# Shared expert's weight pieces first, and the last batch's router and table spread over its tiles

## The chip, the cores and the metric

One Trainium2 chip, one core of it. The time of a kernel is the device time of one execution in microseconds (us); the median of several executions is given, with the lowest and the highest.

## The reference, cut to what matters

A transformer layer on x of 8 batches, 512 tokens, 256 channels, in fp32: adaptive layer norm, causal attention with 16 query heads on 4 key heads, then a second layer norm and a mixture of experts.

```python
h = _layernorm(x) * (1 + ca) + sa
x = x + ga * attention(h)
h = _layernorm(x) * (1 + cb) + sb
# ffn: 15 routed experts, 2 of them for each token, and one shared expert
probs = softmax(h @ gate_w.T); weights, indices = top_k(probs, 2)
for i in range(15):
    y = y + (silu(h @ w1[i].T) * (h @ w3[i].T) @ w2[i].T) * combine[:, i:i + 1]
z = silu(h @ sw1.T) * (h @ sw3.T) @ sw2.T
return x + gb * (y + z)
```

The inner width of each expert is 176. The outputs are compared in fp32.

## The kernel before, in words

Every fp32 product is made of three fp16 products: each operand is split into a high part (ScalarE casts) and a low part (VectorE or GpSimd subtracts), and `split_product` (L1333) multiplies hi by hi, hi by lo and lo by hi.

**Attention** goes batch by batch (`project_phase`, `attention`). The second layer norm (LN2), the router and the scatter of batch b run in the attention of batch b+1, so for the last batch (b = B-1 = 7) nothing is left that would hide them. They stand at the joint to the second phase.

**The experts** are worked on as 112 tiles of 128 tokens by `run_tiles` (L356): 32 shared tiles (n < NSH = 32), where every token goes through expert 15, then 80 routed tiles, whose tokens and expert come from a table that the kernel computes from the counts of the router. A step g runs four stages of four tiles, on each engine in program order (`stages`, L344): "t1" of tile g+3 (TensorE transposes x, ScalarE copies xT_hi, VectorE subtracts xT_lo), "up" of tile g+2 (six products, then silu and hh), "t2" of tile g+1 (transposes, aT_hi, aT_lo), and "dn" of tile g (six products and the result `ys`, L1305 or L1314). Ahead of each step every engine runs its `ahead(g)`, where pieces of the joint's work are put. A product "dn" may start when all results but the last two are taken from the banks of PSUM.

**What has to be done at the joint.** (a) The expert weights: w13 (two of 128 rows by two halves, 1408 KB each, pieces 0 to 3) and w2 (88 rows, two by two halves, 704 KB each, pieces 4 to 7). `stage_piece` (L436) loads one into one of three staging buffers, `weights_hi` (L790) casts it, `weights_lo` (L1168, VectorE) or `down_lo` (L631, POOL) and `own_lo` (L1175, VectorE, the shared expert's 256 columns of w2) make the low part. Pieces 0 and 1 are cast in the last batch's attention. (b) LN2 of batch 7: `residual` (L996), an add into xs (L1188), `statistics`, `inverse_std` on POOL (L516), `modulate_last` (L887). (c) Its router: `rows_transpose` (L1349), `rows_hi`, `rows_lo`, `logits` (L1508), `router_logits` to `router_idxs` (L1087 to L1155) and `count` (L1517). (d) Its scatter: 8 indirect stores on POOL (`scatter`, L566), and 16 stores of pad rows (L665). (e) The table: `table_columns` (L1208) and `table_rows` (L1239) on VectorE, with three transposes between (L1556). SyncE loads tile 32, the first routed one, only after the table, the pads and `batch_sent` (which `end_scatter` on POOL gives).

**Order around the joint.** SyncE (SP) first loads tiles 0 to 7, then pieces 5 and 6, the gates (1 MB), piece 7, stores hm_b of batch 7, then loads tiles 8 to 31, each when tile n-8 has been transposed. POOL adds each shared result to x (`shared_add`, L640) and VectorE writes result n only after add n-8; between two scatters or two pads stands one such add. TensorE, ScalarE and VectorE have in `ahead`: g = 0 row transposes and piece 7, g = 2 logits, g = 3 exponentials (another table of ScalarE's functions than silu, loaded before and back after), g = 4 and 5 the choice of experts, g = 6 counts, rows and indices, g = 7 table columns, g = 9 table rows.

The waits of "up" (the first) and of "dn" in the code of TensorE that the change touches:

```python
                        if n == 0:
                            pe.wait_ge(piece_lo_set, 4)
                        ...
                        if n == 0:
                            pe.wait_ge(own_lo_set, 2)
                        if n == NSH:
                            pe.wait_ge(down_lo_set, 4)
```

## Time and profile before

| | |
|---|---|
| median of 3 runs (lowest to highest) | 1449.62 us (1449.25 to 1450.09) |
| the profiled execution, its own time | 1449.13 us |
| its span in the trace | 1447.5 us |
| TensorE, VectorE, ScalarE, POOL busy | 1293.9, 1268.1, 807.2, 902.2 us |
| mean granted clock of TensorE | 0.959 |

The span is what the trace shows between the first and the last instruction; what the execution takes beyond it is outside of it. Busy times add up instructions; TensorE's clock is given as a share of its full 2.4 GHz. Times in rows count from the start of the span.

### The profile page before, as it was taken

How to read it: one execution, taken by the hardware profiler on the slowest of the kernel's cores; microseconds unless marked ns; L12 is line 12 of the kernel's file. 1: busy time of each engine (PE TensorE's matmuls, PEld its weight loads, DVE VectorE, ACT ScalarE, POOL GpSimd, SP SyncE). 2: the span in 40 equal slices, each digit the busy share in tenths (PEclk: the TensorE clock that was granted, in tenths of full speed). 3: DMA queues.
4: the chain of work that ended last, by engine and by line, in shares of the span. 5: the costliest groups of instructions: out<-in, count | busy, mean ns of one | idle time of the engine just before them, and what ended most of it. 6: DMA issues, size and time to landing. Idle time of an engine off the chain costs nothing. (4 is left out here: it accounts for less than half of the span.)

```text
span 1447.5 us, 29331 instructions
## 1 busy us (share of the span) xinstructions
PE 1293.9 (89%) x9791; PEld 908.8 (63%) x9791; DVE 1268.1 (88%) x2874; ACT 807.2 (56%) x2213; POOL 902.2 (62%) x1108
## 2 busy tenths in 40 slices
PE   2869999999999999999999999999998469999950
PEld 0337766766676677667666766776666348888840
DVE  5989889999989989999999999898986567999967
ACT  3248637843882596378438825963794544444420
POOL 0465458657856774786578557747864555556555
PEclk7899999999999999999999999999999789999985
DMA  6350131123104210411231043004132624344437
GB/s 244 102 145 17 30 81 38 34 71 94 47 1 107 70 35 20 116 42 34 60 103 45 5 101 76 27 16 118 45 122 73 189 63 123 104 126 129 127 120 255
DMA packets 78654, 121.30 MB, mean 84 GB/s; under 512 B 11711, under 2 KB 49730, under 8 KB 77388
## 3 DMA queue, kind: packets, MB, share of 16 engines
q1 hardware_dynamic: 66604, 96.18, 24.4%
q0 software_dynamic: 7680, 19.06, 3.9%
q10 hardware_dynamic: 4224, 4.19, 0.8%
q8 instruction: 82, 1.34, 0.4%
q14 instruction: 64, 0.52, 0.1%
HBM read 49.96 MB, written 29.57 MB: 55 GB/s over the span
## 5 line engine op out<-in xcount | busy, mean ns | idle before, releaser
L563 POOL TENSOR_TENSOR pr<-pr,rinv 128x512 f32<-128x512 f32 (+3 forms) x512 | 361.8, 737 | 155.0 <-DVE rinv L982 154.4
L553 POOL TENSOR_TENSOR rot<-rot,rt 128x512 f32<-128x512 f32 x160 | 208.8, 1310 | 206.3 <-DMA rt<-rot 205.2
L725 ACT ACTIVATE pr<-ps,negm 128x512 f32<-128x512 f32 (+3 forms) x512 | 266.0, 536 | 96.5 <-DVE negm L977 96.0
L977 DVE TENSOR_REDUCE negm<-ps 128x1 f32<-128x512 f32 (+3 forms) x512 | 221.8, 479 | 22.9 <-PE ps L1420 22.0
L711 ACT CAST qk_hi<-rot 128x512 f16<-128x512 f32 x160 | 99.2, 620 | 237.8 <-POOL rot L553 237.6
L988 DVE SCALAR_TENSOR_TENSOR pt_lo<-ps,pt_hi 128x512 f16<-128x512 f32 (+1 forms) x384 | 215.6, 590 | 4.1 <-ACT pt_hi L733 4.1
L959 DVE TENSOR_TENSOR rot<-ps,ropes 128x1024 f32<-128x1024 f32 x160 | 194.6, 1221 | 23.7 <-PE ps L1337 16.7
L733 ACT ACTIVATE pt_hi<-ps 128x512 f16<-128x512 f32 (+1 forms) x384 | 188.0, 533 | 19.0 <-PE ps L1439 14.8
L1439 PE MATMUL ps<-ident,pr 128*128 128x128 f32 x1280 | 171.2, 277 | 16.9 <-DVE pt_lo L988 14.9
L1439 PEld LDWEIGHTS ps<-ident,pr 128*128 128x128 f32 x1280 | 139.9, 142 | 33.1 <-DVE pt_lo L988 16.5
L1335 PE MATMUL ps<-qk_hi 128*128 128x512 f16 (+3 forms) x512 | 153.7, 300 | 7.2 <-ACT pr L725 7.2
L1335 PE MATMUL ps<-pt_hi,v_hi 128*128 128x512 f16 (+3 forms) x512 | 154.5, 302 | 4.7 <-DVE lg L1089 4.1
L1336 PE MATMUL ps<-pt_lo,v_hi 128*128 128x512 f16 (+3 forms) x512 | 154.5, 302 | 0.0
L964 DVE TENSOR_TENSOR qk_lo<-rot,qk_hi 128x512 f16<-128x512 f32 x160 | 151.7, 948 | 2.7 <-ACT qk_hi L711 2.7
L1336 PE MATMUL ps<-qk_lo,qk_hi 128*128 128x512 f16 (+3 forms) x512 | 153.3, 299 | 0.0
L1337 PE MATMUL ps<-qk_hi,qk_lo 128*128 128x512 f16 (+3 forms) x512 | 153.2, 299 | 0.0
L1337 PE MATMUL ps<-pt_hi,v_lo 128*128 128x512 f16 (+3 forms) x512 | 148.0, 302 | 0.0
L1336 PE MATMUL ps<-wo_lo,qk_hi 128*128 128x256 f16 x512 | 139.6, 273 | 0.0
L1335 PE MATMUL ps<-wo_hi,qk_hi 128*128 128x256 f16 x512 | 139.6, 273 | 0.0
L1337 PE MATMUL ps<-wo_hi,qk_lo 128*128 128x256 f16 x512 | 139.6, 273 | 0.0
L1335 PE MATMUL ps<-hT_hi,wqkv_hi 128*128 128x512 f16 x320 | 123.3, 385 | 12.2 <-DVE rot L959 10.7
L1336 PE MATMUL ps<-hT_lo,wqkv_hi 128*128 128x512 f16 x320 | 123.0, 384 | 0.0
(206 smaller groups left out, 3060.5 us busy)
## 6 DMA issues: line engine op xcount, KB each, us to landing
rt<-rot SPq DMA_DIRECT2D x320, 128.0 KB, 2.4
xt<-expert_in SPq DMA_DIRECT2D x80, 130.0 KB, 2.1
yk<-results SPq DMA_DIRECT2D x16, 512.0 KB, 6.6
stage<-w_t SPq DMA_DIRECT2D x4, 1408.0 KB
expert_in<-hm_b SPq DMA_DIRECT2D x8, 512.0 KB, 6.1
xt<-expert_in SPq DMA_DIRECT2D x32, 128.0 KB, 2.3
out<-yo ACTq DMA_DIRECT2D x8, 512.0 KB, 5.0
rows_b<-mod_rows SPq DMA_DIRECT2D x8, 384.0 KB, 3.8
```

The source lines that it names most:

```text
L553: nc.gpsimd.tensor_tensor(rt1[:, r, :], rt1[:, r, :], rt2[:, r, :], ALU.subtract).then_inc(qk_rotated, 1)
L563: last = nc.gpsimd.tensor_tensor(p, p, rinv[:, slot, i:i + 1].to_broadcast([128, w]), ALU.mult)
L725: nc.scalar.activation(pr[:, slot, P_AT[i]:P_AT[i] + w], ps[:, bank, col:col + w], ACT.Exp, bias=negm[:, slot, i:i + 1], accum_out=rsum[:, ...
L733: nc.scalar.activation(pt_hi[:, h % 2, at:at + w], ps[:, bank, 0:w], ACT.Copy, scale=PSCALE).then_inc(probs_t_hi, 1)
L959: nc.vector.tensor_tensor(rot[:, r, :, :], ps[:, chunk_bank(n), :].unsqueeze(1).to_broadcast([128, 2, S]), ropes[:, :, :], ALU.mult).then_ ...
L964: nc.vector.tensor_tensor(qk_lo[:, n, :], rt1[:, n % RSLOTS, :], qk_hi[:, n, :], ALU.subtract).then_inc(qk_lo_set, 1)
L977: nc.vector.tensor_reduce(negm[:, slot, i:i + 1], ps[:, bank, col:col + 128 * (i + 1)], AX.X, ALU.max, negate=True).then_inc(max_ready, 1)
L988: nc.vector.scalar_tensor_tensor(pt_lo[:, h % 2, at:at + w], ps[:, bank, 0:w], PSCALE, pt_hi[:, h % 2, at:at + w], ALU.mult, ALU.subtract) ...
L1335: nc.tensor.matmul(dst, a_hi, b_hi, start=first, stop=False, skip_group_check=True)
L1336: nc.tensor.matmul(dst, a_hi, b_lo, start=False, stop=False, skip_group_check=True)
L1337: return nc.tensor.matmul(dst, a_lo, b_hi, start=False, stop=last, skip_group_check=True)
L1439: last = nc.tensor.transpose(ps[:, bank, col + (i - j) * 128:col + (i - j + 1) * 128], pr[:, h % GRP, at:at + 128], ident[:, :])
```

## The change

- The order of w13's pieces turns: the half that holds the shared expert (h = 1) comes first, for both k. Tile 0's up product waits for two pieces, not four; pieces 2 and 5 are loaded before the last projections end, piece 6 after tiles 0 to 7, piece 3 before load 12, piece 7 before load 24.
- Pieces 6, 3 and 7 are cast in quarters on ScalarE in steps 9 to 12, 14 to 17 and 20 to 23; piece 3's low part is made in quarters on VectorE in steps 24 to 27.
- POOL makes the low parts of pieces 4 and 5 before `inverse_std`, that of piece 6 after shared add 9, and that of piece 7 after the pads.
- LN2's four tiles are modulated in steps -3 to 0; row transposes in steps 0 and 3, logits 6, exponentials 8, choice 9 and 10, marks 11 and 12, hot 13, counts 14, rows 15, indices 16, table 17 to 21, its transposes 22, its rows 23.
- The gates come in two loads (2 and 6 batches), between the loads of tiles 0 to 7, and VectorE waits for them at results 0 and 8.
- All of the router's and the table's PSUM use goes to bank 5; "t2" then has bank 4 alone, and waits for aT_lo of the tile before.

```diff
         P2 = [(w13_hi[:, k, h * PIECE:(h + 1) * PIECE], w13_lo[:, k, h * PIECE:(h + 1) * PIECE], 128, PIECE)
-              for k in range(KK) for h in range(2)]
+              for h in (1, 0) for k in range(KK)]
...
-        STAGE_OF = [0, 1, 0, 1, 2, 0, 1, 2]
+        STAGE_OF = [0, 1, 0, 1, 2, 1, 2, 2]
+        PARTS = 4
...
-            for n in (2, 3, 5, 6):
-                sp.wait_ge(piece_lo_set, {2: 1, 3: 2, 5: 3, 6: 4}[n])
-                if n == 5:
-                    sp.wait_ge(head_projected, B * NH)
-                    sp.wait_ge(shared_rows_stored, 16 * B)
-                    for r in range(UNR):
-                        load_shared(r)
-                stage_piece(n)
-            sp.dma_start(gates[:, :, :], mscr[:, 5 * D:6 * D].unsqueeze(0).to_broadcast([128, B, D])).then_inc(gates_loaded, 16)
+            sp.wait_ge(piece_lo_set, 1)
+            stage_piece(2)
+            sp.wait_ge(piece_lo_set, 2)
+            stage_piece(5)
+            sp.wait_ge(head_projected, B * NH)
+            sp.wait_ge(shared_rows_stored, 16 * B)
+            for r in range(UNR):
+                load_shared(r)
+                if r in (2, UNR - 1):
+                    of = slice(0, 2) if r == 2 else slice(2, B)
+                    sp.dma_start(gates[:, of, :], ...
             sp.wait_ge(down_lo_set, 1)
             sp.wait_ge(own_lo_set, 1)
-            stage_piece(7)
+            stage_piece(6)
...
             for n in range(UNR, NSH):
                 sp.wait_ge(tile_transposed, n - UNR + 1)
+                if n == 12:
+                    sp.wait_ge(down_lo_set, 2)
+                    sp.wait_ge(own_lo_set, 2)
+                    stage_piece(3)
+                if n == 24:
+                    sp.wait_ge(down_lo_set, 3)
+                    stage_piece(7)
...
             down_lo(4)
+            down_lo(5)
             inverse_std(2 * B - 1)
-            for n in range(5, len(P2)):
-                down_lo(n)
-            for n in range(5):
+            for n in range(10):
                 shared_add(n)
+            down_lo(6)
             begin_scatter(B - 1)
             for j in range(2 * TT):
                 scatter(j)
                 if j % 2:
-                    shared_add(5 + j // 2)
+                    shared_add(10 + j // 2)
...
                 if e % 2:
-                    shared_add(5 + TT + e // 2)
+                    shared_add(10 + TT + e // 2)
             end_scatter(B - 1)
-            for n in range(5 + TT + NE // 2, NSH):
+            down_lo(7)
+            for n in range(10 + TT + NE // 2, NSH):
                 shared_add(n)
...
-            for n in (2, 4, 3, 5):
+            for n in (4, 2, 5):
                 weights_hi(n)
+            def weights_hi_part(n, q):
+                hi, lo, p, w = P2[n]
+                c = slice(q * w // PARTS, (q + 1) * w // PARTS)
+                st = STAGE[STAGE_OF[n]][0:p, c]
+                act.wait_ge(piece_loaded[STAGE_OF[n]], STAGED[n])
+                if n < 2 * KK:
+                    nc.scalar.activation(hi[:, c], st, ACT.Copy, scale=WSCALE).then_inc(up_hi_set, 1)
+                else:
+                    nc.scalar.activation(st, st, ACT.Copy, scale=WSCALE).then_inc(piece_scaled, 1)
+                    act.wait_ge(piece_scaled, 2 + (n - 6) * PARTS + q + 1)
+                    nc.scalar.copy(hi[:, c], st).then_inc(piece_hi_set, 1)
             def ahead(g):
-                if g == -3:
-                    weights_hi(6)
-                if g == 0:
-                    for m in range(2):
-                        rows_hi(2 * B - 1, m)
-                    weights_hi(7)
-                if g == 3:
+                if g in (1, 4):
+                    rows_hi(2 * B - 1, g // 4)
+                if g == 8:
                     router_exps(B - 1)
+                if 9 <= g < 9 + PARTS:
+                    weights_hi_part(6, g - 9)
+                if 14 <= g < 14 + PARTS:
+                    weights_hi_part(3, g - 14)
+                if 20 <= g < 20 + PARTS:
+                    weights_hi_part(7, g - 20)
...
-            for n in range(4):
-                weights_lo(n)
+            weights_lo(0)
+            weights_lo(1)
+            own_lo(4)
+            weights_lo(2)
+            own_lo(5)
             residual(B - 1)
-            own_lo(4)
...
             statistics(2 * B - 1, (B - 1) * TT)
-            modulate_last(B - 1)
-            own_lo(5)
...
+                if -3 <= g < -3 + TT:
+                    modulate_last(B - 1, g + 3)
+                if g in (2, 5):
+                    rows_lo(2 * B - 1, g // 3)
...
-                        if n == 0:
-                            pe.wait_ge(piece_lo_set, 4)
-                        if n == 11:
-                            pe.wait_ge(table_step, TABSTEPS)
+                        if n == 0:
+                            pe.wait_ge(piece_lo_set, 2)
+                        if n == NSH:
+                            pe.wait_ge(piece_lo_set, 3 + PARTS)
...
                         pe.wait_ge(act_ready, n + 1)
+                        if n > 0:
+                            pe.wait_ge(act_t_lo, n)
```

## Rows read from the trace of the kernel before

**Rows 1.** The page, TensorE's busy tenths in 40 equal slices.
```profile
PE   2869999999999999999999999999998469999950
```

**Rows 2.** Busy time by window: PE, PEld, DVE, ACT, POOL, then clock, DMA share, GB/s.
```profile
1130.40:1150.60 20.20, 0.95 (x5) 0.40 (x4) 12.79 (x25) 8.31 (x7) 10.97 (x10) 0.59 0.84 216
1150.60:1196.60 46.00, 33.59 (x234) 23.95 (x235) 29.33 (x115) 20.70 (x50) 23.65 (x23) 0.81 0.25 76
1196.60:1233.20 36.60, 36.60 (x297) 29.87 (x296) 26.36 (x75) 17.83 (x56) 20.92 (x34) 1.00 0.41 118
1150.60:1155.40 4.80, 4.73 (x22) 3.14 (x23) 1.42 (x6) 2.40 (x6) 3.42 (x1) 0.60 0.59 171
```

**Rows 3.** Timeline of TensorE: first transposes of tiles 31 and 32.
```profile
1231.21 0.38 PE L1575 MATMUL ps<-ident,xt 128*128 128x128 f32 x2
...
1233.20 0.38 PE L1575 MATMUL ps<-ident,xt 128*128 128x128 f32 x2
```

**Rows 4.** Timeline of TensorE at the first expert product: start, us, engine, line, operation.
```profile
1150.67 0.47 PE L1335 MATMUL ps<-w_hi,xT_hi 128*128 128x352 f16 x1 [16.64 <-DVE xT_lo L1278]
```

**Rows 5.** Timeline of ScalarE from 1141 to 1150.
```profile
1141.84 1.91 ACT L798 ACTIVATE stage<-stage 88x2048 f32<-88x2048 f32 x1 [13.16 <-DMA stage<-w_t]
...
1149.79 0.63 ACT L826 CAST xT_hi<-ps 128x256 f16<-128x256 f32 x2
```

**Rows 6.** Timeline of VectorE from 1131 to 1146.
```profile
1132.86 3.17 DVE L1179 TENSOR_TENSOR w_lo<-rt,w_hi 88x256 f16<-88x256 f32 x1
1135.95 1.21 DVE L1188 TENSOR_TENSOR xs<-xs,xn 128x1024 f32<-128x1024 f32 x1
...
1138.76 0.37 DVE L868 BATCH_NORM_AGGREGATE mv<-bst 128x2 f32<-128x6 f32 x4
...
1140.80 1.66 DVE L899 SCALAR_TENSOR_TENSOR hm_b<-xn,rstd,rows_b 128x256 f32<-128x256 f32 x4
1145.71 0.42 DVE L1179 TENSOR_TENSOR w_lo<-stage,w_hi 88x256 f16<-88x256 f32 x1 [3.25 <-ACT w_hi L800]
```

**Rows 7.** Timeline of POOL (GpSimd) from 1114 to 1140.
```profile
1114.45 3.76 POOL L569 DMA_INDIRECT expert_in<-hm_b,idxs  x1 [0.17 <-issue]
...
1132.17 3.57 POOL L637 TENSOR_TENSOR w_lo<-rt,w_hi 88x1792 f16<-88x1792 f32 x1
...
1139.49 1.10 POOL L521 TENSOR_TENSOR rstd<-vare,cst 128x4 f32<-128x4 f32 x1
```

**Rows 8.** Timeline of VectorE: results of tiles 0, 2, 3 and 6.
```profile
1161.49 0.41 DVE L1305 SCALAR_TENSOR_TENSOR ys<-ps,gates 128x256 f32<-128x256 f32 x1
...
1167.27 0.41 DVE L1305 SCALAR_TENSOR_TENSOR ys<-ps,gates 128x256 f32<-128x256 f32 x1
...
1171.99 0.41 DVE L1305 SCALAR_TENSOR_TENSOR ys<-ps,gates 128x256 f32<-128x256 f32 x1
...
1180.70 0.41 DVE L1305 SCALAR_TENSOR_TENSOR ys<-ps,gates 128x256 f32<-128x256 f32 x1
```

**Rows 9.** Timeline of POOL: begin, one wait, and end of the last batch's scatter and pads.
```profile
1179.95 0.19 POOL L376 TENSOR_TENSOR carry<-ident 128x1 f32<-128x1 f32 x1 [3.78 <-DVE idxs L1155]
...
1196.17 0.72 POOL L644 TENSOR_TENSOR xs<-xs,ys 128x256 f32<-128x256 f32 x1 [1.04 <-DVE ys L1305]
...
1214.68 0.20 POOL L376 TENSOR_TENSOR carry<-ident 128x1 f32<-128x1 f32 x1
```

**Rows 10.** The view of DMA issues: destination, source, engine, count, KB each, us to landing.
```profile
xt<-expert_in SPq DMA_DIRECT2D x80, 130.0 KB, 2.1
...
expert_in<-small POOLq DMA_DIRECT2D x16, 130.0 KB, 2.5
```

**Rows 11.** Groups by line, 1129 to 1234: busy us, mean ns, idle before.
```profile
L569 POOL DMA_INDIRECT expert_in<-hm_b,idxs x8 | 7.8, 980 | 1.9 <-issue 1.9
```

**Rows 12.** Timeline of all engines in the even stretch.
```profile
1300.83 0.42 DVE L1298 TENSOR_TENSOR aT_lo<-ps,aT_hi 88x256 f16<-88x256 f32 x1
...
1302.00 0.38 PE L1596 MATMUL ps<-ident,small 128*88 128x128 f32 x2
```

More of the change, by code:

```diff
@@ L264, in adaln_moe_kernel @@
         result_evacuated = sem("result_evacuated")
-        gates_loaded = sem("gates_loaded")
+        gates_loaded = [sem(f"gates_loaded{k}") for k in range(2)]
         shared_added = sem("shared_added")
@@ L896, in modulate_last @@
                 dve.wait_ge(batch_sent, b + 1)
-                for i in range(TT):
-                    dve.wait_ge(xn_set, b * TT + i + 1)
-                    nc.vector.scalar_tensor_tensor(hm_b[:, i, 0:D], xn[:, i, :], rstd[:, i:i + 1], rows_b[:, 1, :],
-                                                   ALU.mult, ALU.add).then_inc(ln2_done, 1)
+                dve.wait_ge(xn_set, b * TT + i + 1)
+                nc.vector.scalar_tensor_tensor(hm_b[:, i, 0:D], xn[:, i, :], rstd[:, i:i + 1], rows_b[:, 1, :],
+                                               ALU.mult, ALU.add).then_inc(ln2_done, 1)
             dve.wait_ge(x0_loaded, 16)
@@ L1207, in _, with table_counts @@
             cnt, tiles, cum, off, base = (tcnt[:, k, :] for k in range(5))
-            def table_columns():
+            hot0, hot1 = thot[:, 0, :], thot[:, 1, :]
+            col = [tcol[:, k:k + 1] for k in range(6)]
+            def table_counts():
                 then(nc.vector.tensor_copy(runu[:, 0:E], run[0:1, :]))
@@ L1223, in table_columns, with table_experts @@
                 then(nc.vector.scalar_tensor_tensor(base, off, -128.0, call(C_E0, E), ALU.mult, ALU.add))
-                hot0, hot1 = thot[:, 0, :], thot[:, 1, :]
-                col = [tcol[:, k:k + 1] for k in range(6)]
+            def table_experts():
                 then(nc.vector.tensor_scalar(hot0, cum[0:NRT, :], tok[0:NRT, 0:1], None, ALU.is_le))
@@ L1247, in table_rows @@
                 assert step[0] == TABSTEPS
             def ahead(g):
-                if g == 0:
-                    for m in range(2):
-                        rows_lo(2 * B - 1, m)
-                    dve.wait_ge(gates_loaded, 16)
-                if g == 2:
+                if -3 <= g < -3 + TT:
+                    modulate_last(B - 1, g + 3)
+                if g in (2, 5):
+                    rows_lo(2 * B - 1, g // 3)
+                if g == 7:
                     router_logits(B - 1)
-                if g == 4:
+                if g == 9:
@@ L1267, in ahead @@
                     router_idxs(B - 1)
-                if g == 7:
+                if g == 17:
                     dve.wait_ge(running_counts, B + 1)
-                    table_columns()
-                if g == 9:
+                    table_counts()
+                if g == 18:
+                    table_tiles()
+                if g == 19:
+                    table_bases()
+                if g == 20:
+                    table_experts()
+                if g == 21:
+                    table_starts()
@@ L1272, in ahead @@
+                if g == 23:
                     table_rows()
+                if 24 <= g < 24 + PARTS:
+                    weights_lo_part(3, g - 24)
             def tile_step(u, r, routed=None):
@@ L1526, in count @@
                 for j in range(TT):
-                    last = nc.tensor.matmul(ps[:, R_BANK, at:at + E], ones[:, :], hot16[:, j, :],
+                    last = nc.tensor.matmul(ps[:, route_bank(b)[1], at:at + E], ones[:, :], hot16[:, j, :],
                                             start=(j == 0), stop=(j == TT - 1), skip_group_check=True)
@@ L1544, in ahead @@
                 if g == 0:
-                    for m in range(2):
-                        rows_transpose(hm_b, 2 * B - 1, m, ln2_done, B - 1)
-                if g == 2:
-                    pe.wait_ge(result_evacuated, g + 1)
+                    rows_transpose(hm_b, 2 * B - 1, 0, ln2_done, B - 1)
+                if g == 3:
+                    pe.wait_ge(rows_t_lo, (2 * B - 1) * 2 + 1)
+                    rows_transpose(hm_b, 2 * B - 1, 1, ln2_done, B - 1)
+                if g == 6:
                     logits(B - 1)
-                if g == 6:
-                    pe.wait_ge(result_evacuated, g + 1)
+                if g == 14:
                     count(B - 1)
-                if g == 9:
+                if g == 22:
                     pe.wait_ge(table_step, TABCOLS)
                     for k in range(2):
-                        last = nc.tensor.transpose(ps[0:1, 3, k * 128:k * 128 + NRT], tcol[:, k:k + 1], ident[0:NRT, 0:NRT])
-                    last = nc.tensor.transpose(ps[:, 3, 256:256 + NRT], trow[:, :], ident[0:NRT, 0:NRT])
+                        last = nc.tensor.transpose(ps[0:1, 5, k * 128:k * 128 + NRT], tcol[:, k:k + 1],
+                                                   ident[0:NRT, 0:NRT])
+                    last = nc.tensor.transpose(ps[:, 5, 256:256 + NRT], trow[:, :], ident[0:NRT, 0:NRT])
                     last.then_inc(table_transposed, 1)
```

73 lines of the change are left out of this document (44 added, 29 removed).

## The prediction

> **What bounds the kernel now.** I read the page first: in the 40 slices TensorE is full nearly everywhere and drops to 4 and 6 tenths in slices 31 and 32 [rows 1]. Each slice is 36.2 us, so this is the joint at 1130 to 1200 us between attention and the tiles of the mixture of experts. The windows around the joint give its size: 0.95 us of TensorE work in the 20.2 us before the first expert product, 33.59 in the next 46.0, and then 36.60 of 36.60, with the clock at 1.00 [rows 2]. From there to the end of the tiles one tile follows the other every 1.99 us (two transposes "t1" of one tile at 1231.21, of the next at 1233.20) [rows 3], and ScalarE, VectorE and GpSimd follow. So only what moves the start of that even run counts, and its first routed tile (32) is my milestone: its t1 is at 1233.20 and everything behind it stays.
>
> TensorE ends its projections at about 1130.4, transposes tiles 0 and 1, and then waits 16.64 us for xT_lo of tile 0, until 1150.67 [rows 4]. The timeline of ScalarE tells why: the copy of tile 0's transposes stands behind weight piece 6 in program order, whose DMA holds the queue up until 1141.84, and runs only at 1149.79 [rows 5]. VectorE meanwhile does the second layer norm of the last batch, up to 1142.46 [rows 6].
>
> **Part 1, shared expert first; pieces in quarters.** ScalarE then has only pieces 4, 2 and 5 to convert after attention, and is free by about 1126. Tile 0 is copied when it lands, about 1133. The wait goes to VectorE and POOL, where the layer norm is next. POOL now does both `down_lo(4)` and `down_lo(5)` ahead of `inverse_std`; the first took 3.57 us, a power and an add 1.3 us [rows 7]. A VectorE subtraction of 256 columns, 0.42 us elsewhere in the trace, took 3.17 us beside it and ended 0.3 us after it [rows 6, 7], so I let a VectorE operation with two SBUF inputs and a POOL operation exclude each other. The sum: POOL starts piece 4 at about 1131.2 (the 2.5 us of weights_lo(3), which stretched its carrier to 1.33, are gone) and ends at 1134.8; the residual add (1.21) follows to 1136.0; statistics take 2.0 (from the end of the add at 1137.16 to 1139.13) and end at 1138.0; POOL does piece 5 from 1136.0 to 1139.6, then 1.3 for the deviation, 1140.9; one tile of hm_b and its xT_lo cost 0.42 each and a few handovers, so the first product starts at **1142.0** instead of 1150.67. Bounds: 1141 if piece 5 doesn't delay, 1144 if POOL takes both pieces ahead of the residual add.
>
> From first product to first result the kernel before needs 1161.49-1150.67 = 10.8 us [rows 4, 8], of which 3.8 are piece 7 on ScalarE, now elsewhere; 0.8 are added by the fourth layer norm tile. Result 0 comes at **1150**.
>
> **Part 2, router and table in steps.** Result 0 to result 15 is 15 steps, 29.9 us at 1.99. Added: 2.7 for the two table loads around the exponentials (the step that holds them before took 1171.99-1167.27 = 4.72) [rows 8]; 2.0 on TensorE for 8 row transposes, 24 products of the logits and 10 plus 4 of the counts, at the durations that they have now; 2.0 for `router_choice` (1.6 us of VectorE beside the 1.26 us that a tile takes) and for piece 6 on ScalarE, 2 times 0.6 us in each of steps 9 to 12; 1.7 for clock. For the clock the first 4.80 us after the wait were granted 0.60 on the mean, near the lower of the two levels, 1.2 GHz of 2.4 [rows 2]. Sum 38.3; result 15 at 1188.3, and the row indices of the last batch (step 16) at **1188.8**; before they came at 1179.9. Rows_hi, rows_lo, marks, hot and the quarters of piece 3 fit into the 0.73 us that VectorE has left in a step and count nothing; if they don't fit, see the first rival.
>
> **Part 3, what is late next: POOL's chain.** The last batch's rows are scattered, then 16 pad rows are written, with shared adds between, and only then may SyncE load tile 32. That ran from 1179.95 to 1214.88, 34.9 us, with 1.2 us of waiting for VectorE inside, so 33.7 us of its own [rows 9]. Before, it began at tile 7 and was over by tile 20, so nobody waited. Now it begins at step 16 and the 13 steps to step 29, where tile 32 is transposed, last 26 to 29 us. TensorE will wait. After the chain: the last pad lands 1.1 us later (2.5 from issue [rows 10]), a register load and the issue 0.7, the load 2.1 [rows 10], 0.1 to TensorE: 4.0. Tile 32 is transposed at 1188.8+33.7+4.0 = **1226.5**. The shared adds in this chain come every 2.4 to 3.1 us and hold up VectorE's results 21 to 29 too, but inside the same wait. TensorE waits about 10 us in one piece and resumes at the half clock, as after 1134: by the 4.80 us at 0.60 that costs 1.9 [rows 2]; between 0 and 2.4.
>
> SBUF contention is the other term here: `weights_lo(3)` now runs in quarters in steps 24 to 27, four times 0.8 us (3.09 whole), beside the pads. A scatter beside two such operations took 3.76 us; the eight of the last batch take 0.98 on the mean [rows 7, 11]. Bounded by 0 and 3.2 us, I take 0.7, since a pad has 0.6 us of slack in its register load.
>
> The Trainium skill, page "SBUF — State Buffer", section "SBUF: two separate sides", states that the pair of ports shared by VectorE and GpSimd is an exclusive lock, given to whoever starts first. By it alone each quarter could stop POOL for its full length, and 3.2 would stand in the sum for 0.7, which gives 2.5 us more.
>
> **Edits at nothing.** The new wait of the second transposes ("t2") for aT_lo of the tile before: aT_lo starts at 1300.83 and ends at 1301.25, the next t2 starts at 1302.00 [rows 12], 0.75 us of slack in every step; without it this would be paid 111 times. Gates in two loads: one issue of 0.39 us more on SP, between shared tiles, hidden by the wait till 1142; VectorE needs them only at 1150. Pieces 3 and 7 on SP between loads 11 and 12, and 23 and 24: each stands in front of loads that are due 8 tiles ahead; if piece 7's wait for `down_lo(6)` lasted over 8 tiles, the tiles would stop. `down_lo(6)` on POOL (2048 columns for the 1792 of 3.57 us, so 4.1) falls in steps 12 to 15, before the indices; `down_lo(7)` after the pads, 4.1 us, needed at step 32, 6 us on. The last LN2 store on SP moves from 1142.5 to 1149, ahead of load 8, needed at 1159. Banks of PSUM: one for the router makes second halves wait for first ones, but they are three steps apart.
>
> **Sum.** 1226.5+1.9+0.7 = 1229.1 against 1233.2: 4.1 us less. The profiled execution took 1449.13 us (span 1447.5), so 1445.0; the median of the three runs is 0.5 higher, 1449.62, and 1445.5 stands to it. Of 21.5 us that TensorE's joint seems to offer, most is taken back by POOL. Two measurements of this kernel differ by about 0.2%, 2.9 us.
>
> **Rivals.**
> 1. *The steps are longer (ends slower).* Between results 3 and 6 steps of 2.90 us stand now, (1180.70-1171.99)/3 [rows 8]; there VectorE had whole router phases in one step, which speaks against it, but ScalarE and VectorE take turns in each new step, which speaks for it. Fifteen such steps and the table loads put the indices at 1150+43.5+2.7+0.5 = 1196.7, and the chain of POOL behind them gives 1237.0: 1453.4. It decides from the indices' time: after 1192.9 the change gains nothing, after 1195.8 it is slower by over 0.2%.
> 2. *POOL doesn't bind.* If the chain from the indices to the load is shorter when it need not wait, TensorE goes on: 13 steps and 3 us of table after 1188.8 give 1217.8, 15.4 less: 1434.2. Against it: the rows show one wait of 1.04 us in it, and otherwise POOL's instructions back to back [rows 9].
> 3. *Quick joint.* Early steps at 1.99 with the clock full, the indices at 1184, and the restart without the slow clock: 1221.7, 11.5 less: 1438.1.
> 4. *POOL is held by VectorE in the chain.* Three of the eight scatters grow by 2.8 us (3.76 for 0.98) beside the table, and the quarters stop POOL for all their 3.2: 11.6 instead of 0.7, so 1456.4. Against it: the scatters of before ran beside the same table and took 0.98 [rows 11]. This is what the rule of the Trainium skill named above would do if the table's operations held the ports.
> 5. *The start doesn't move as said:* the first product stays near 1148 because DMA of pieces, gates and tiles lands late (0.84 of DMA was busy there [rows 2]): 6 us later, 1451.5.
>
> **How the numbers follow.** Forecast 0.54 (1441 to 1449); rival 1 0.14, rival 2 0.06, rival 3 0.12, rival 4 0.06, rival 5 0.08. The forecast's own spread of some 3 us puts over a fifth of it within 0.2% of no change. Faster: 0.43+0.06+0.12 = 0.61 and a little of rival 5, 0.62. Slower: most of rivals 1 and 4, 0.16. Same: 0.22. The range 1437.5 to 1453.0 leaves out rival 2, rival 4 and half of rival 1.
>
> **What would show it.** First product at 1141 to 1144; result 0 near 1150; indices near 1189; 33 to 36 us from there to end_scatter; a wait of TensorE for the DMA of xt of about 10 us at step 29, the half clock after it; then 1.99 us a tile to the end. Wrong would be: no such wait (rival 2), steps of 2.9 (rival 1), or pads of over 1.2 us (rival 4).

## The result, and the profile after

The change takes the kernel from 1449.43 us (median of 4 runs, 1447.4 to 1450.09) to 1436.12 (1435.64 to 1437.47): a ratio of 0.991, 95% interval 0.9894 to 0.9925. The profiled execution took 1436.19 us, its span 1434.6 against 1447.5: 12.9 less, where I had forecast 4.1. The direction was right, the size was a third of what came, and 1436 lies outside the range.

The page after, TensorE's busy tenths in 40 slices. The slices are counted from 0. The hole of slices 31 and 32 [rows 1] has become a shallow one, and a new one has opened in slice 33, at 1184 to 1220 us:

```profile
PE   2779999999999999999999999999998788999950
```

Windows after, with the columns of [rows 2]. Up to the first product TensorE is as idle as before, but for a shorter time; the half clock follows it. TensorE's 2.35 idle us in 1210 to 1220 are new, and from 1240 on it has none:

```profile
1130.40:1141.00 10.60, 1.18 (x4) 0.58 (x4) 5.72 (x15) 2.03 (x3) 9.67 (x9) 0.55 0.71 221
1141.00:1145.00 4.00, 3.75 (x14) 2.21 (x15) 2.70 (x8) 0.69 (x2) 0.00 (x0) 0.50 0.42 119
1145.00:1150.00 5.00, 5.00 (x42) 4.17 (x41) 3.99 (x12) 2.98 (x9) 0.72 (x1) 0.98 0.33 103
1210.00:1220.00 10.00, 7.65 (x50) 5.11 (x48) 6.95 (x16) 2.94 (x10) 9.97 (x12) 0.84 0.35 104
1220.00:1230.00 10.00, 9.14 (x71) 6.73 (x70) 9.83 (x32) 4.50 (x14) 4.30 (x7) 0.99 0.37 99
1240.00:1380.00 140.00, 140.00 (x1128) 114.18 (x1127) 131.08 (x494) 67.48 (x212) 83.43 (x141) 1.00 0.40 118
```

TensorE's timeline: the first product [rows 4], and tile 32's t1 [rows 3], which now waits for its load, but for 2.18 us and not for 10:

```profile
1141.25 0.47 PE L1401 MATMUL ps<-w_hi,xT_hi 128*128 128x352 f16 x1 [8.49 <-DVE xT_lo L1340]
...
1216.92 0.69 PE L1642 MATMUL ps<-ident,xt 128*128 128x128 f32 x2 [2.18 <-DMA xt<-expert_in]
```

VectorE's timeline: the add of [rows 6], the first of its statistics, the wait for the deviation, result 0 [rows 8], the router's comparison `hot`, results 15 and 28, and what follows tile 32's xT_lo. `second` works on one column; it takes 0.15 us elsewhere:

```profile
1130.69 1.23 DVE L1230 TENSOR_TENSOR xs<-xs,xn 128x1024 f32<-128x1024 f32 x1
...
1132.02 1.39 DVE L895 BATCH_NORM_STATS2 bst<-xs 128x6 f32<-128x256 f32 x4
...
1140.38 0.48 DVE L929 SCALAR_TENSOR_TENSOR hm_b<-xn,rstd,rows_b 128x256 f32<-128x256 f32 x1 [4.74 <-POOL rstd L537]
...
1148.25 0.41 DVE L1371 SCALAR_TENSOR_TENSOR ys<-ps,gates 128x256 f32<-128x256 f32 x1
...
1176.43 2.68 DVE L1157 TENSOR_SCALAR hot<-rep 128x120 f32<-128x120 f32 x1
...
1184.08 0.41 DVE L1371 SCALAR_TENSOR_TENSOR ys<-ps,gates 128x256 f32<-128x256 f32 x1
...
1214.87 0.41 DVE L1371 SCALAR_TENSOR_TENSOR ys<-ps,gates 128x256 f32<-128x256 f32 x1
1218.05 0.42 DVE L1340 TENSOR_TENSOR xT_lo<-ps,xT_hi 128x256 f16<-128x256 f32 x1 [2.78 <-ACT xT_hi L858]
1218.39 2.89 DVE L1345 TENSOR_TENSOR second<-xt,rowno 128x1 f32<-128x1 f32 x1
```

POOL's timeline [rows 7, 9]: the low halves ahead of the deviation, piece 6's low half, begin and end of the chain of scatters and pads, and piece 7's low half right behind it:

```profile
1131.09 4.25 POOL L653 TENSOR_TENSOR w_lo<-rt,w_hi 88x1792 f16<-88x1792 f32 x1
1135.31 3.75 POOL L653 TENSOR_TENSOR w_lo<-stage,w_hi 88x1792 f16<-88x1792 f32 x1
...
1174.95 4.07 POOL L653 TENSOR_TENSOR w_lo<-rt,w_hi 88x2048 f16<-88x2048 f32 x1 [3.28 <-ACT w_hi L839]
...
1184.94 0.19 POOL L381 TENSOR_TENSOR carry<-ident 128x1 f32<-128x1 f32 x1 [5.91 <-DVE idxs L1185]
...
1212.97 0.18 POOL L381 TENSOR_TENSOR carry<-ident 128x1 f32<-128x1 f32 x1
1213.12 4.06 POOL L653 TENSOR_TENSOR w_lo<-rt,w_hi 88x2048 f16<-88x2048 f32 x1
```

The forecast's milestones beside these: first product 1142.0, measured 1141.25; result 0 at 1150, 1148.25; result 15 at 1188.3, 1184.08; the chain 33.7 us, 28.2 (1184.94 to 1213.15); from its end to tile 32's t1 4.0, 3.8; t1 of tile 32 at 1226.5, 1216.92. At 5.5 us the chain is the largest part of the 9 us between forecast and result. Two groups, POOL's pads from 1184 to 1216, kernel after and then kernel before (count, busy us, mean ns, idle time ahead of them), show where it went: the work is the same; the 6 us of "issue", idle time for which the profile shows no wait of the engine, are gone.

```profile
L681 POOL DMA_DIRECT2D expert_in<-small x16 | 8.8, 554 | 0.0
```

```profile
L665 POOL DMA_DIRECT2D expert_in<-small x16 | 8.9, 553 | 6.1 <-issue 6.0
```

### The profile page after: what moved, and what is told of

It is laid out like the page before. It is cut to its first block and busy times, and to the rows that moved or that the text cites. A ratio compares the mean times of both kernels' runs of the same rounds, so it can differ in the third digit from the quotient of the medians.

```text
span 1434.6 us, 29472 instructions
## 1 busy us (share of the span) xinstructions
PE 1290.9 (90%) x9791; PEld 906.0 (63%) x9791; DVE 1272.0 (89%) x2877; ACT 808.4 (56%) x2228; POOL 902.5 (63%) x1108
## 3 DMA queue, kind: packets, MB, share of 16 engines
q10 hardware_dynamic: 4224, 4.19, 0.8%
## 5 line engine op out<-in xcount | busy, mean ns | idle before, releaser
L989 DVE TENSOR_TENSOR rot<-ps,ropes 128x1024 f32<-128x1024 f32 x160 | 194.4, 1220 | 21.4 <-PE ps L1403 14.3
L750 ACT ACTIVATE pt_hi<-ps 128x512 f16<-128x512 f32 (+1 forms) x384 | 188.0, 532 | 19.0 <-PE ps L1505 14.7
L994 DVE TENSOR_TENSOR qk_lo<-rot,qk_hi 128x512 f16<-128x512 f32 x160 | 154.8, 968 | 3.3 <-ACT qk_hi L728 3.3
L1401 PE MATMUL ps<-hT_hi,wqkv_hi 128*128 128x512 f16 x320 | 122.8, 384 | 13.2 <-DVE rot L989 11.7
```

The lines of the kernel that those rows point to most:

```text
L750: nc.scalar.activation(pt_hi[:, h % 2, at:at + w], ps[:, bank, 0:w], ACT.Copy, scale=PSCALE).then_inc(probs_t_hi, 1)
L989: nc.vector.tensor_tensor(rot[:, r, :, :], ps[:, chunk_bank(n), :].unsqueeze(1).to_broadcast([128, 2, S]), ropes[:, :, :], ALU.mult).then_ ...
L994: nc.vector.tensor_tensor(qk_lo[:, n, :], rt1[:, n % RSLOTS, :], qk_hi[:, n, :], ALU.subtract).then_inc(qk_lo_set, 1)
L1401: nc.tensor.matmul(dst, a_hi, b_hi, start=first, stop=False, skip_group_check=True)
```

## The experiments

Fifteen runs, most as ratios to the kernel before on the same chip. They come from four chips, on which the kernel before had medians of 1448.15 to 1451.79 us, so times in us compare only roughly from one group of runs to another; the ratios do better. The last batch's residual (VectorE, L1032), where attention ends, starts at 1127.7 to 1132.2 us in the profiles, without an order that follows the edits. So I read each profile from there. The columns, all from VectorE's timeline: A, residual to result 0; B, result 0 to 28; C, result 28 to 32 (8.2 with no wait in it); their sum; ratio and median. In the kernel before the residual starts 1.25 us behind TensorE's end (see "Ahead of the residual"), which its A leaves out.

| kernel | A | B | C | sum | ratio | us |
|---|---|---|---|---|---|---|
| before | 29.8 | 72.0 | 8.2 | 110.0 | 1 | 1449.4 |
| the change | 18.8 | 66.6 | 13.9 | 99.3 | 0.991 | 1436.1 |
| after_again | 19.2 | 66.8 | 13.9 | 99.8 | 0.9904 | 1436.4 |
| a_lo5_behind | 16.6 | 66.6 | 13.9 | 97.1 | 0.9896 | 1433.2 |
| a_lo7_early | 18.6 | 68.7 | 12.8 | 100.1 | 0.9924 | 1437.3 |
| a_router2 | 18.8 | 77.0 | 8.2 | 104.0 | 0.9923 | 1439.4 |
| a_both | 13.5 | 75.5 | 8.2 | 97.1 | 0.9903 | 1436.6 |
| a_both_parts20 | 14.4 | 73.5 | 8.2 | 96.1 | 0.986 | 1429.3 |
| a_steps_free | 19.4 | 71.7 | 8.2 | 99.3 | 0.9912 | 1437.5 |
| a_steps_free_start | 14.7 | 71.2 | 8.2 | 94.1 | 0.9873 | 1431.1 |

**1. POOL's chain: b_adds_behind** (kernel before).

```diff
 for j in range(2 * TT):
     scatter(j)
-    if j % 2:
-        shared_add(5 + j // 2)
```

The adds 5 to 8 move among the pads with the others, numbered on.

> The kernel before, with the four shared adds out of the loop of scatters, so that all adds from 5 on stand among the pads and behind them. Theory: POOL's sequencer runs ahead of POOL and does the register loads of the pads early, unless a shared add in front of them waits for a result; before, add 8 held it until result 8 at 1191.8, and its 16 register loads took 20.1 us from there. Then the first register load comes at about 1181.6 (the table's second step), the pads take 0.55 us each, and end_scatter stands at about 1205 instead of 1214.68. Rival: a pad costs 1.16 us on POOL wherever it stands, and end_scatter stays at 1213 to 1215. Both: the time of the kernel is the same within 0.2%, since nobody waits for this chain in the kernel before.

The chain begins at 1180.35 and its last instruction starts at 1205.54: 25.2 us (34.7 by the same count in the kernel before). The total is 1450.28 in its one run, within the 1445.34 to 1450.56 of the kernel before on that chip: before the change nobody waits for the chain. The records of POOL's sequencer (POOLq), which issues its instructions, tell more. Its register loads for the pads by their line, in the kernel after and in the kernel before: count, duration in ns, start of the first and of the last.

```profile
L680 POOLq TENSOR_LOAD <-runu x16: 284/292/778, 1186.6 to 1206.7; - x16
```

```profile
L664 POOLq TENSOR_LOAD <-runu x16: 286/319/526, 1191.9 to 1212.0; - x16
```

The 16 take 20 to 21 us, whatever the engine does (1181.9 to 1203.1 in this experiment). What differs is when the first is made: 1.7 us behind the chain's begin after the change, 12.0 before. There add 8 stands ahead of the loads, and its result ends at 1191.79, 0.1 us before the first load; this experiment takes that add away, and the first load is made at 1181.9. On the engine nothing shows of it: its last scatter ended as the add could start. The kernel before, VectorE's result 8, then POOL's last scatter and add 8:

```profile
1191.37 0.42 DVE L1305 SCALAR_TENSOR_TENSOR ys<-ps,gates 128x256 f32<-128x256 f32 x1 [0.46 <-PE ps L1337]
...
1191.18 0.96 POOL L569 DMA_INDIRECT expert_in<-hm_b,idxs  x1 [0.30 <-issue]
1192.15 0.74 POOL L644 TENSOR_TENSOR xs<-xs,ys 128x256 f32<-128x256 f32 x1
```

The wait of 1.04 in [rows 9] is that of the next add. With the first load at 8.7 us (a_steps_free) the chain takes 31.3. So in these three kernels the chain is the first register load, 20 to 21 us, and some 2.4 to 2.7 more. After the change the engine's own work is longer than that: 28.2.

**2. Quarters: a_parts1.** `PARTS = 4` becomes `PARTS = 1`.

> The changed kernel with PARTS = 1: pieces 6, 3 and 7 are cast whole in steps 9, 14 and 20, and piece 3's low part is made whole in step 24. Theory: ScalarE and VectorE have about 0.8 to 1.2 us of slack in a step, so 3.8 us in step 9 and 2.6 in step 14 put the indices about 3 to 4 us later, and all of that reaches the end: 1439 to 1441 us. Rival (the quarters are worth nothing, the pipeline of the tiles absorbs whole pieces): 1436 us.

Measured 1439.9, ratio 0.9938 (0.9919 to 0.9957), as the theory said; the indices come 3.3 us later, tile 32's t1 at 1221.81. The quarters are worth some 4 us of the 13.3 (3.8 by the medians, 4.7 from the residual to result 32 in the profiles).

**3. Who stands ahead of the deviation: a_std_between, a_lo5_behind.**

```diff
 down_lo(4)
-down_lo(5)
 inverse_std(2 * B - 1)
+down_lo(5)
```

```diff
 for n in range(10):
     shared_add(n)
+    if n == 0:
+        down_lo(5)
```

The second has the line here and not ahead of the adds.

> The changed kernel with inverse_std between down_lo(4) and down_lo(5). Theory: VectorE's layer norm operations with two SBUF inputs can't run beside POOL's subtraction, so VectorE has its deviation 3.7 us earlier and then waits for down_lo(5) as long; first product and time stay within 1 us of the changed kernel (1435 to 1437). Rival (only the order on POOL holds VectorE up): first product at 1137.7 instead of 1141.2 and 3.4 us off the time, 1432.7.

> The changed kernel with down_lo(5) behind shared add 0, so that POOL does nothing beside the first steps of the tiles. Theory: first product at about 1137.7, 3.4 us earlier, and the same 3.4 us at the indices, at tile 32 and at the end: 1432.7. Rival (the wait for the table functions, for DMA or for POOL's later chain takes the place): 1435 to 1436.

The first gives 1436.8 (0.9926), as its theory said: `rstd` is 3.5 us earlier, counted from the residual, and then VectorE's hm_b stands 3.80 us beside the low half that starts with it. The second gives 1433.16, 0.9896 (0.9876 to 0.9915); its profile is 2.2 us shorter from the residual to result 32. VectorE's timeline of the second shows the next one in line: the add that took 1.23 beside piece 4 now takes 4.08.

```profile
1129.96 4.08 DVE L1231 TENSOR_TENSOR xs<-xs,xn 128x1024 f32<-128x1024 f32 x1
```

**4. Both low halves behind: a_lo45_behind** (as above, `if n < 2: down_lo(4 + n)`).

> The changed kernel with both low halves of the down weights (down_lo of pieces 4 and 5) moved on POOL behind the first two shared adds. In the run with only piece 5 moved, VectorE's last x add took 4.08 us because it stood against POOL's low half of piece 4 (3.57 us). Theory (that contention is on the path to the first product): x add back to about 1.2 us, rstd at about 1133.5, first product about 2.5 to 3 us before that run's (xT_lo at about 1135.2), and as nothing else lies between it and tile 32's wait, the whole gains 2.5 us on that run: about 1430.6 us. Rival (something else sets the first product, such as the last batch's output projection or the load of the first tile): no more than 1 us earlier, 1432 to 1434. Second rival: two low halves among the first results block VectorE's results there and give it all back: 1433 or more.

Measured 1439.98, 0.9937. The theory and the first rival missed; the second rival's "1433 or more" held, but not for its reason. The start came as said (residual to first xT_lo 6.4 us, 11.4 after the change), but VectorE stood 5.70 us at tile 8. SP's queue has piece 6's wait for `down_lo(4)`, which ended at 1149.48, ahead of tile 8's load; SP's timeline, the piece's load and then the store and the tiles:

```profile
1149.51 0.32 SPq L449 DMA_DIRECT2D rt<-w_t  x1
1149.87 0.39 SPq L475 DMA_DIRECT2D expert_in<-hm_b  x1
1150.31 2.50 SPq L452 DMA_DIRECT2D xt<-expert_in  x4
```

A wait on SP that cost nothing before becomes the path when the work that it waits for is moved.

**5. Piece 7's low half: a_lo7_early, a_lo7_last.**

```diff
-STAGE_OF = [0, 1, 0, 1, 2, 1, 2, 2]
+STAGE_OF = [0, 1, 0, 1, 2, 1, 2, 0]
...
 end_scatter(B - 1)
-down_lo(7)
```

It is loaded with piece 6, cast in steps 9 to 12 (piece 6 in 5 to 8), and subtracted ahead of the scatter. The other kernel has it behind the last add.

> The changed kernel with piece 7 staged in the slot that piece 2 leaves, cast four steps earlier, and its low half done by POOL before the last batch's scatter, where POOL waits 5.9 us for the indices; so behind the scatter only the seven adds are left. Theory (the low half of piece 7 beside tile 32's first steps held VectorE's op that tells the choice for 2.89 us and the adds held more, 3.4 us in all given back): tile 32's first step at about 1217 as now, and about 3 us less behind it: about 1433 us. Rival (a low half costs VectorE about the same wherever it stands): the first step 2.5 us later, the total 1435.5 to 1437, no change.

> The changed kernel with the low half of piece 7 behind the seven last shared adds, not ahead of them. It runs then at about 1217.8 to 1222, beside tile 32's first steps, and has to be done for its second product at about 1223. Theory (a low half blocks whichever VectorE instruction of fp32 rows stands against it, about 3 us): no change, 1435.5 to 1437. Rival (only the place just ahead of tile 32's first step is bad): 2 to 3 us less, about 1433.5. If it is late for the second product: 1438 or more.

Early: 1437.28, 0.9924, near the rival's 1435.5 to 1437. `second` is quick, but C falls only from 13.9 to 12.8: the rest of it is the wait itself. TensorE's timeline of a_lo7_early, where nothing stands in VectorE's way:

```profile
1218.05 0.44 PE L1642 MATMUL ps<-ident,xt 128*128 128x128 f32 x2 [2.23 <-DMA xt<-expert_in]
...
1220.21 0.64 PE L1667 MATMUL ps<-ident,small 128*88 128x128 f32 x2
```

The second pair of transposes runs at 0.64 us for 0.38, and result 29 comes 6.2 us behind result 28 where 2.04 is the pitch. A wait of 2.2 us costs 4.2. Last: 1441.35, 0.9948, its third case. POOL came to the low half only at 1227.59, as the last add waits for the last shared result; `goal` of a later tile stood 3.98 us beside it, and the first routed product waited for it.

**6. Two steps earlier: a_router2, a_both, a_both_parts20.** The steps of router and table are two smaller from the logits on (the second transposes one), POOL begins after nine adds. a_both adds experiment 4 with SP mended:

```diff
 if n == 12:
-    sp.wait_ge(down_lo_set, 2)
+    sp.wait_ge(down_lo_set, 1)
...
+    stage_piece(6)
+if n == 14:
+    sp.wait_ge(down_lo_set, 2)
```

a_both_parts20 does piece 3's low quarters in steps 20 to 23 instead of 24 to 27.

> The changed kernel with the last batch's router and the table two steps earlier each (transposes at steps 0 and 2, logits 4, choice 7, count 12, indices 14, table 15 to 21), and POOL's scatter begun after nine adds. In the changed kernel TensorE waited 2.2 us for tile 32's load, but result 29 came 7.7 us behind result 28 where the pitch is 2.04 us: with the low half of piece 7 early, where nothing stood against VectorE, it still came 6.2 us behind. So theory: a wait of 2.2 us costs 4.2 us, as the pipeline of four stages fills again at half clock, and the low half of piece 7 costs 1.1 to 1.5 us there. With the indices two steps (3.5 to 4 us) earlier the load of tile 32 is there in time, no wait, result 29 a pitch behind result 28: 4 us less, 1431 to 1432.5 us. Rival (the wait costs its own 2.2 us and no more): 1434. Second rival (crowding the router's steps costs as much as it gives): 1436 or more.

> The router two steps earlier as in a_router2, and both low halves of pieces 4 and 5 behind shared adds 0 and 1, with the load of piece 6 queued behind the loads of tiles 8 to 11 on SP and that of piece 3 behind tile 13's. In the run with both moved, the layer norm took 6.4 us from the residual to the first tile's low half (11.4 in the changed kernel), but VectorE waited 5.7 us at tile 8, whose load stood on SP behind piece 6's wait for the low half of piece 4. Theory (that queue was the whole loss): no wait at tile 8, first product at about 1136 to 1138, and the two gains add: 4 of the router's and 4 to 5 of the start, 1427 to 1428.5 us. Rival (the low halves among the first results cost VectorE what they gave at the start): 1431 to 1432, the same as a_router2.

> a_both with VectorE's four quarters of piece 3's low half at steps 20 to 23, not 24 to 27. In a_both and a_router2 TensorE did not wait for tile 32, but VectorE's second quarter stood from 1201.1 for 7.82 us: it began just ahead of POOL's low half of piece 7 (4.05 us) and got through only when the first shared adds behind it had run. Theory (VectorE instructions whose operands all lie in SBUF cannot run beside a long POOL instruction; those that read PSUM can): with no such instruction between the end of the scatter and tile 32's first step, the 7.0 us go: result 32 at about 1218.7 rather than 1225.6 by the profile, the run 6 to 7 us under a_both, ratio to the kernel before 0.985 to 0.987. Rival (VectorE loses its time to POOL elsewhere, at the goals of tiles 32 to 36 or in a table step): 1 to 3 us under a_both.

a_router2, 1439.36 (0.9923), is in its second rival's range: TensorE never waits for tile 32, C is 8.2, and B is 10.4 longer. a_both, 1436.57 (0.9903), missed both forecasts by over 4 us: it has the start, 5.3 us, and nearly the same B. VectorE's and POOL's timelines of a_both tell why:

```profile
1201.10 7.82 DVE L1225 SCALAR_TENSOR_TENSOR w_lo<-stage,w_hi 128x704 f16<-128x704 f32 x1
1208.84 0.41 DVE L1341 TENSOR_TENSOR xT_lo<-ps,xT_hi 128x256 f16<-128x256 f32 x1
```

```profile
1201.92 0.74 POOL L661 TENSOR_TENSOR xs<-xs,ys 128x256 f32<-128x256 f32 x1
1202.60 0.20 POOL L381 TENSOR_TENSOR carry<-ident 128x1 f32<-128x1 f32 x1
1202.76 4.05 POOL L654 TENSOR_TENSOR w_lo<-rt,w_hi 88x2048 f16<-88x2048 f32 x1
1206.77 4.77 POOL L661 TENSOR_TENSOR xs<-xs,ys 128x256 f32<-128x256 f32 x5
```

The quarter takes 0.88 us elsewhere. Here it starts at 1201.10; POOL then has an add, a low half and more adds ready, one behind the other, and the quarter comes through at 1208.92, when the first of the adds behind the low half are done. a_router2's takes 7.81 in the same place. In the change the chain ends two steps later, and the quarters are over by then (1212.4). In a_both_parts20 the long block is gone, but its profile has result 32 only 0.8 us earlier than a_both's: the quarters now share steps with the table, which become 5.2, 3.2 and 3.4 us long. The median says 1429.34, ratio 0.986 (0.9836 to 0.9885), 7.2 us less than a_both's on another chip, 6.2 by the ratios, where I had expected 6 to 7. But its five runs lie 6.2 us apart and the profiled one took 1433.16, while a_both's profiled run, 1432.9, is the shortest of its four. By these two profiles the gain is one of 1 us, the rival's; the 6 to 7 of the medians stay unexplained, and no profile shows one of its three short runs (1427.95 to 1429.34).

**7. Does the spreading earn anything? a_steps_of_before, a_steps_free, a_steps_free_start, after_again.** Router and table go back to the steps of the kernel before, POOL begins after four adds and makes the low halves of pieces 6 and 7 behind the scatter:

```diff
-if g in (2, 5):
-    rows_lo(2 * B - 1, g // 3)
-if g == 7:
+if g in (0, 1):
+    rows_lo(2 * B - 1, g)
+if g == 2:
     router_logits(B - 1)
...
-if g == 15:
+if g == 6:
     expert_rows(B - 1)
```

> The changed kernel with router and table at the steps of the kernel before (transposes at steps 0 and 1, logits 2, choice 4, marks 5, count and indices 6, table 7, its rows 9), and POOL's scatter begun after four adds; layer norm 2, pieces and gates stay as changed. It prices the spreading by itself. Theory A (spreading only moves the same work, and delays the indices by ten steps): indices cast at about 1168, POOL's chain, now held by the results for its adds, ends at about 1200, TensorE does not wait for tile 32, the 2.2 us of wait and the half clock are gone: about 1433 us. Theory B (crowded, the router's chain of instructions stalls TensorE, which the spreading hides): the results up to number 10 come 6 us or more later than in the changed kernel, of which the wait gives back 2.2: about 1440 us.

1445.7 (0.9981), over both forecasts, and it told little: SP's load of piece 7 waited for `down_lo(6)`, the shared tiles' loads behind it, and VectorE stood 8.91 us. a_steps_free stages piece 6 in the slot of piece 2 and piece 7 in the spare one, so that the loads of both wait for no low half of POOL's. a_steps_free_start adds `if n < 2: down_lo(4 + n)` and has piece 3's load behind tile 13's.

> Router and table at the steps of the kernel before, as in a_steps_of_before, but piece 6 staged in the slot that piece 2 leaves and piece 7 in the spare one, so that SP's load of piece 7 waits for nothing; the low halves of pieces 6 and 7 run right behind the scatter, ahead of the weights' quarters on VectorE. In a_steps_of_before, result 0 came at 1148.35 and result 20 at 1199.90, the changed kernel's at 1148.25 and 1196.33; the pitch there was 1.99 us against the changed kernel's 2.6 to 3.6 in table steps. Theory A (spreading moves the same VectorE work and gains nothing; it delays the indices, so that TensorE waits): results reach 28 at about 1216, 1 us behind the changed kernel's 1214.87, tile 32 is not waited for, result 32 at about 1224 against 1228.7: 1431 to 1432.5 us. Theory B (spreading earns its keep, crowded steps and the low halves cost more than the wait): result 32 at 1229 or later, 1436 or more.

> a_steps_free with the low halves of pieces 4 and 5 behind shared adds 0 and 1. In a_both this brought the first tile's low half from 1140.8 to 1134.8. Theory A (two gains add): 5 to 6 us under a_steps_free, 1426 to 1427 us. Theory B (POOL, held by the two low halves, is late with adds and scatter, or VectorE's crowded steps are hit): 0 to 3 us under a_steps_free.

> The changed kernel once more, unaltered, on the chip of the two others: ratio 0.989 to 0.993, as measured before. It shows how far the runs of one kernel lie apart from chip to chip, against which the differences of 2 to 3 us are to be read.

a_steps_free: 1437.51, 0.9912 (0.9889 to 0.9935), against 0.9904 (0.9881 to 0.9927) of the change on that chip. That is theory B's "1436 or more", but the parts say that the spreading did not earn more than its wait. Spread (the change), the shared tiles take 66.6 us; crowded (a_steps_free), 71.7. Crowded, tile 32 costs 8.2; spread, 13.9. The spread kernel earns 5.1 us in B and pays 5.7 in C, by the delay of the indices that spreading is made of. The 5.1 are not the steps alone, as the low halves stand elsewhere too: 2.1 of them are a quarter of piece 3 that stands beside adds in a_steps_free (3.01 us for 0.88), and against them the spread kernel has `hot` beside `down_lo(6)`, whose step is 2.2 us over the pitch. a_steps_free_start: 1431.1, 0.9873 (0.9849 to 0.9898), 6.4 us under a_steps_free: the gains add, theory A's size (5.2 by the profiles). With a_both_parts20 it is the fastest version tried; their intervals overlap. All four of its runs (to 1432.78) lie below all four of after_again (from 1435.61) on the same chip; the ratio of a_both_parts20 lies below the change's 0.9894 to 0.9925 with its whole interval.

**8. Gates: a_gates_late.** Both loads behind piece 6's.

```diff
 stage_piece(6)
+for k, of in enumerate((slice(0, 2), slice(2, B))):
+    sp.dma_start(gates[:, of, :], ...)
```

> The changed kernel with both loads of the gates put back behind piece 6's load on SP, where they have to wait for the low half of piece 4 (1135.3); the wait stays at the results. Theory (the loads are hidden in either place, since the first result needs them at 1148): no change, ratio within 0.002 of the changed kernel's 0.991. Rival (the two loads next to the last batch's store of LN2's rows and tile 8's load delay tile 8): VectorE waits at tile 8's first step, 1 to 3 us more.

1436.41, 0.9899 (0.9874 to 0.9923): no change, as the theory said.

## Why the prediction missed

**What came as forecast.** TensorE's joint shrinks, result 0 comes 13.2 us earlier, POOL's chain behind the indices then sets tile 32, and TensorE waits for the DMA of xt at step 29 with the half clock behind it; but that wait is 2.18 us and not about 10.

**The step that failed** is "33.7 us of its own", the chain's length (measured 28.2): 5.5 of the 9 us. I took POOL's instructions "back to back" for the engine's need. They stood in the pace of the sequencer: add 8 had held it until its result was there, so the 16 register loads began 12 us into the chain, and the pads show it as 6.0 us of "issue". After the change the results are there when the adds ask, the loads begin at 1.7 us, and the pads cost 0.55 us each with nothing between (experiment 1). This is the premise of rival 2, to which I had given 0.06, since the rows "show one wait of 1.04 us". That was another wait; the one that mattered does not show on the engine, only in what its sequencer could not do meanwhile. Rival 2's end did not come: POOL still binds, by 2.18 us.

**Terms of the wrong size.** They make the rest of the 9 us. The 15 steps: 38.3 against 35.8. The table loads (4.72 in one step) were exact. The 1.7 for the clock was not there, as the clock was 0.98 from 1145 to 1150, before and at result 0. Piece 6's quarters cost next to nothing: steps 10 to 12, which hold three of them, take 1.63 to 2.02 us. One term at nothing did cost: `hot` stood 2.68 us beside `down_lo(6)`, and its step took 4.19 for 1.99. Result 0: 1.75 us earlier than 1150, of which 1.0 lies between first product and result 0 (7.0 us where the sum has 8.0). The first product was 0.75 off, with a different course: VectorE's add got in ahead of piece 4's low half, whereas in seven of the other profiles it stood 4 us beside it. The 21.5 us that the joint was said to offer stand in no row shown and in no term.

**Behind tile 32's t1** I had 1.9 for the clock and 0.7 for contention, 2.6; measured is 3.3 (from tile 32's t1 to result 32 it is 11.82 us after the change and 8.51 before). The contention sat elsewhere: not in the quarters, which ran at 0.87 beside pads and held no pad up (0.0 idle; the last two adds among the pads took 0.82 and 0.98 for 0.74), but in `second` beside `down_lo(7)`, of which the refill hides all but 1.1 us. The prediction took from the Trainium skill ("SBUF — State Buffer", "SBUF: two separate sides") the exclusive lock of the shared pair of ports, and let it hold for a quarter beside anything on POOL, 2.5 us more. That page of the Trainium skill has a VectorE instruction with two SBUF inputs take the lock only against a GpSimd instruction that reads SBUF. Here no pad was held; beside POOL's arithmetic the traces agree with a lock for a whole instruction: 4.08, 3.80 and 2.89 us for instructions of 1.23, 0.48 and 0.15. The 7.82 us of a_both, over several POOL instructions, are more than one such hold.

**What the right sum would have been.** With the chain at 28.2 and all else as forecast, tile 32's t1 is at 1188.8+28.2+4.0 = 1221.0, and 2.6 behind it 1223.6: 9.6 us less, 1440.0, inside the range. The steps and the start make the rest.

**The rest.** Rival 3, with 1438.1 the nearest, was near by luck. It has the indices at 1184 (measured 1184.9), but its chain is the same 33.7, and its restart without the slow clock did not come (3.3 us behind t1). Of the edits at nothing, `down_lo(6)` and `down_lo(7)` cost the 2.2 and 1.1 us named above. No cost shows of the gates (experiment 8), the waits on SP in the change's own order, and the new wait of t2, as the even pitch stays 1.99. Rival 5, a start held up by DMA, is out.

**Ahead of the residual.** Of the 12.9 us in the span 2.3 lie ahead of the residual, which starts at 1131.72 before and at 1129.43 after. TensorE's last projection product and VectorE around it, kernel before and then kernel after:

```profile
1130.20 0.27 PE L1337 MATMUL ps<-wo_hi,qk_lo 128*128 128x256 f16 x1
...
1128.71 3.09 DVE L1172 SCALAR_TENSOR_TENSOR w_lo<-stage,w_hi 128x2816 f16<-128x2816 f32 x1 [3.09 <-ACT w_hi L796]
1131.72 1.22 DVE L1002 SCALAR_TENSOR_TENSOR xn<-ps,rows_b 128x1024 f32<-128x1024 f32 x1
```

```profile
1129.12 0.27 PE L1403 MATMUL ps<-wo_hi,qk_lo 128*128 128x256 f16 x1
...
1129.43 1.22 DVE L1032 SCALAR_TENSOR_TENSOR xn<-ps,rows_b 128x1024 f32<-128x1024 f32 x1 [1.35 <-PE ps L1403]
```

Before, VectorE is still in the low part of the fourth w13 piece (`weights_lo(3)`) when TensorE is done, and the residual waits 1.25 us for it. The change has taken that instruction out of its way, and the residual starts as TensorE ends, as it does in every profile of the changed kernel and its variants. So 1.2 of the 2.3 are the change's, which the prediction did not count for VectorE, and add to the 10.7 that the table shows.

**Still open:** the other 1.1. TensorE's last projection product starts at 1127.4 to 1131.9 in kernels whose attention is the same, and no run ties its time to the change.

## What to carry to other kernels

- Time a chain on an engine from its sequencer's records too: here POOL's register loads ran ahead of the engine, but not past a wait. Ask where each wait holds them back, before taking a chain's length along to another place.
- A wait of TensorE need not be paid at its length: here 2.2 us cost 4.2. When work is spread over steps to even them out, count what its last product then makes late; here 5.1 us earned, not all by the steps, were 5.7 us paid.
- An instruction on GpSimd for which nobody waits yet (the low half of a weight) can cost VectorE nearly its full length. Its place is beside VectorE instructions that read PSUM.

## What the runs showed of the hardware

Beside GpSimd arithmetic of some 4 us, VectorE's instructions with two SBUF tensors as inputs stood until it was through: the add into xs 4.0 to 4.6 us for 1.23 in seven profiles, hm_b 3.80 for 0.48, a comparison of one column 2.9 for 0.15. So did `hot`, a tensor-scalar comparison of 120 columns with one SBUF tensor, 2.68 us. Not every instruction on SBUF did: the four statistics (BATCH_NORM_STATS2) took 1.39 us beside `down_lo(4)` and 1.40 with GpSimd idle [rows 6]. The subtractions xT_lo and aT_lo and the shared results, which read PSUM, never took over 0.43 in any profile. Against GpSimd instructions that follow each other without a gap VectorE doesn't get in between them at once: the 7.82 us above were an add, a low half and the first adds behind it.

GpSimd's sequencer took 20.1 to 21.2 us for 16 register loads of pads in the six kernels where they were read, whatever the engine did. Ahead of them a wait for a semaphore held it back (first load 12.0 us into the chain), and none of that showed as a wait of the engine.
